# Spreading only the newly reached chunks in a graph kernel's segment sums

## The chip, the cores and the metric

The kernel runs on one core of one Trainium2 chip. The metric is the device time of one execution in microseconds (us). Engines are named as in the profile: PE (TensorE matmul), PEld (its weight load), DVE (VectorE), ACT (ScalarE), POOL (GpSimd), SP (SyncE); a name with q behind it (ACTq) is what that engine's queue does itself, such as issuing a DMA.

## The reference, cut to what matters

100,000 nodes with 64 features each and 50,000 edges (src, dst, a type out of 8, a weight). Four residual layers follow each other; in each, `h` is the normed and rectified `x`, and rows of `h` are gathered by one end of the edges and summed by the other:

```python
neigh = segment_sum(h[src], dst) / max(degree, 1)        # layer 0, twice
h = relu(h @ W_self + neigh @ W_neigh + b)
out1 = segment_sum(h[dst], src)                           # layer 1: summed by src
out2 = relu(sum_r segment_sum(h[src] @ W[r] * (type == r), dst) + h @ self.T)
out3 = segment_sum(h[src] * edge_weight, dst)             # layer 3
```

Each is added to `x`. All of it is float32.

## The kernel before, in words

**Sorting (`place_edges`).** Nodes are cut into NB = 196 blocks of 512 (128 partitions with C = 4 nodes each). Edges are ranked by destination block and again by source block; POOL scatters them into two tables in that order (L150), which come back to SBUF as `edges[a]`: T = 392 chunks of 128 edges, one edge a partition. Per edge the table holds the row to gather, minus the number of its target group of four nodes (field 1) and which of the four it is (field 2). Meanwhile PE and ACT make the first layer's products.

**Slots.** `slots(a)` (L402) turns the block starts into a list of slots. A slot belongs to one block and covers K = 3 consecutive chunks; a block with more chunks gets a second slot. Rows `ids` hold the slot's block numbers and first chunk, `keep` is 0 where a block starts anew and 1 where the sum goes on, and `base` is the block's first group of nodes, in one column a slot. `iters[a]` is the number of rounds of U = 4 slots that the loops run.

**Phases.** `phase` (L489) is run five times: A and B (layer 0, destination sort), C (layer 1, source sort), D (layer 2, by relation, destination sort), E (layer 3, destination sort). In each, POOL gathers all 392 chunks into `far`, one indirect DMA a chunk (L676), in groups of G = 8; `landed` counts groups that have arrived. Every engine goes through the slots in a written order: `steps` calls the stages of a list one after the other for slot n plus a lead, and the body of the loop holds four slots. A stage is never passed by a later one on its engine.

For each slot:

- The place matrix says which edge goes to which of the block's 128 groups. In A, B and D, DVE makes it in one instruction (L861). In C and E (`chained`), DVE makes three differences, chunk field plus `base`, into `rel` (`relate`, L852, eight slots ahead), and ACT forms three distances with them as bias (L760) and a clipped 1 - distance (L765).
- The spread (L870, five slots ahead, on DVE) multiplies each gathered row with a mask of four, so that it stands in the columns of its node: K x C x 64 = 768 elements a partition (780 in A, which also counts degrees). It waits for the sum of the slot two back (`spread` and, outside C and E, `place` have two buffers) and, once in four slots, for `landed`.
- PE adds the K products place x spread into PSUM (L702; the profile shows six passes). In C and E the old `x` is added first (L700).
- DVE adds the running sum of the block (`add_up`, L934), and the rest differs: A has degrees, mean (L951), own row (L959), transposes (L715), dense product (L722, L724); B has the mean, own row and the sum with `x` (L970); C norms the gathered rows by groups (L880 to L901) and the result by pairs of slots (L986 to L1011), with ACT's squares and roots (L771, L776, L795, L799); D turns the gathered rows by relation (L912, L735, L744, L787, L920) and has the block's own product (L715, L806, L696); E norms the gathered rows by groups.
- Stores: ACT issues them in A, B, C and E (L636, L639; in C also the normed rows, L649), after loading the block's number from `ids` into a register (L632, L647); SP in D. SP fetches blocks (L658).

The wait of the spread and its place on DVE, before the change:

```python
                w, c = before(u, r, 2)
                until(dve, summed[w], c)
```

Of the kernel before, what the change touches and what calls it, by code (L numbers as in the profile page):

```python
# [13 lines left out]
NCH = T + K  # L14
# [5 lines left out]
SMAX = NB + -(-5 * T // 6)  # L20
# [5 lines left out]
FREED = 1024  # L26
FAR = 1.0e6
# [36 lines left out]
def place_edges(nc, io, keepers):  # L64

    with ExitStack() as ctx:
# [25 lines left out]
        s_i, e_i, first_i = (sb(n, [128, NB + 1], i32) for n in ("s_i", "e_i", "first_i"))  # L92
        first, nwin, stretched, nslot, shifted, floor_, slot0, slot1 = (
            sb(n, [128, NB]) for n in ("first", "nwin", "stretched", "nslot", "shifted", "floor", "slot0", "slot1"))
        cols = sb("cols", [128, 6, J])
        aux = sb("aux", [128, 8, J])
        aux_i = sb("aux_i", [128, 3, J], i32)
# [24 lines left out]
        def _(sp):  # L122
# [11 lines left out]
            for a in range(2):  # L134
                sp.dma_start(edges[a][:, 0:T, :].rearrange("p t w -> p (t w)"),
                             io["tab"][a].rearrange("(p t) w -> p (t w)", t=T)).then_inc(edges_in, 16)
# [146 lines left out]
        def _(dve):  # L283
# [11 lines left out]
            for a in range(2):  # L295
                link(v.memset(edges[a][:, T:NCH, :], 0.0))
                v.memset(edges[a][:, T:NCH, 1:2], FAR)
# [104 lines left out]
            def slots(a):  # L402

                link(v.tensor_copy(s_i[:, :], srow[a][:, 0:NB + 1]))
                link(v.tensor_scalar(e_i[:, :], srow[a][:, 0:NB + 1], 127.0, None, ALU.add))
                link(v.tensor_scalar(first_i[:, :], s_i[:, :], 7, None, ALU.logical_shift_right))
                link(v.tensor_scalar(e_i[:, :], e_i[:, :], 7, None, ALU.logical_shift_right))
                v.tensor_copy(first[:, :], first_i[:, 0:NB])
                link(v.tensor_tensor(nwin[:, :], e_i[:, 1:NB + 1], first_i[:, 0:NB], ALU.subtract))
                link(v.tensor_scalar(nwin[:, :], nwin[:, :], 1.0 / K, 1.0 / K, ALU.mult, ALU.add))  # L410
                link(v.tensor_scalar(nwin[:, :], nwin[:, :], ROUND, ROUND, ALU.add, ALU.subtract))
                link(v.tensor_scalar(nwin[:, :], nwin[:, :], 1.0, None, ALU.max))
                link(v.tensor_scalar(stretched[:, :], nwin[:, :], 2.0, None, ALU.is_gt))
                link(v.scalar_tensor_tensor(out=nslot[:, :], in0=stretched[:, :], scalar=1.0, in1=nwin[:, :], op0=ALU.add, op1=ALU.mult))

                link(v.tensor_scalar(s_i[:, 0:NB], first[:, :], 2.0, None, ALU.add))
                link(v.tensor_scalar(s_i[:, 0:NB], s_i[:, 0:NB], 1, None, ALU.logical_shift_right))
                link(v.tensor_copy(floor_[:, :], s_i[:, 0:NB]))
                link(v.tensor_scalar(floor_[:, :], floor_[:, :], -3.0, 0.0, ALU.add, ALU.max))
# [13 lines left out]
                for j in range(J):  # L433
                    for k, table in ((1, slot0), (2, first), (3, nwin)):
                        link(v.scalar_tensor_tensor(out=junk[0][:, 0:NB], in0=iota[:, 0:NB], scalar=cols[:, 0, j:j + 1],
                                                    in1=table[:, :], op0=ALU.is_equal, op1=ALU.mult, accum_out=aux[:, k, j:j + 1]))
                ends, at, chunk, wins, many, left, odd, real = (aux[:, k, :] for k in range(8))
                link(v.tensor_tensor(at, pidx[:, :], at, ALU.subtract))
                link(v.tensor_scalar(many, wins, 2.0, None, ALU.is_gt))
                link(v.scalar_tensor_tensor(out=real, in0=many, scalar=1.0, in1=wins, op0=ALU.add, op1=ALU.mult))  # L440
                link(v.tensor_tensor(real, at, real, ALU.is_ge))
                link(v.tensor_copy(aux_i[:, 0, :], at))
                v.tensor_scalar(aux_i[:, 1, :], aux_i[:, 0, :], 1, None, ALU.bitwise_and)
                link(v.tensor_scalar(aux_i[:, 2, :], aux_i[:, 0, :], 1, None, ALU.logical_shift_right))
                v.tensor_copy(odd, aux_i[:, 1, :])
                link(v.tensor_copy(left, aux_i[:, 2, :]))
                link(v.tensor_tensor(odd, odd, many, ALU.mult))
                link(v.tensor_tensor(real, real, odd, ALU.max))
                link(v.tensor_tensor(left, left, at, ALU.subtract))
                link(v.tensor_tensor(left, left, many, ALU.mult))  # L450
                link(v.tensor_tensor(left, left, at, ALU.add))
                link(v.scalar_tensor_tensor(out=chunk, in0=left, scalar=float(K), in1=chunk, op0=ALU.mult, op1=ALU.add))
                link(v.tensor_scalar(chunk, chunk, float(T), None, ALU.min))
                link(v.tensor_scalar(left, chunk, -1.0, float(T), ALU.mult, ALU.add))
                link(v.tensor_tensor(left, left, real, ALU.mult))
                v.tensor_tensor(cols[:, 2, :], chunk, left, ALU.add)
                v.tensor_scalar(cols[:, 3, :], cols[:, 4, :], -1.0, 1.0, ALU.mult, ALU.add)
# [14 lines left out]
                for half in range(2):  # L472
                    dve.wait_ge(rows_made, 2 * a + half + 1)
                    for f, out in enumerate((ids[a][:, 0, :], ids[a][:, 1, :], ids[a][:, 2, :]) if half == 0 else (keep[a][:, :], ids[a][:, 3, :], base[a][:, :])):
# [707 lines left out]
```

## Time and profile before

| | |
|---|---|
| median of 3 runs | 4785.03 us (4775.88 to 4788.97) |
| profiled execution | 4764.45 us, span 4762.6 us |
| mean granted TensorE clock | 0.894 |
| busy in the span | DVE 3852.9, PE 3394.0, POOL 3229.0, PEld 2445.2, ACT 1457.5 us |
| spreads of A | 1158.0 to 1811.4 us |
| spreads of B | 1840.7 to 2446.1 us |
| spreads of C | 2487.3 to 3282.9 us |
| spreads of D | 3330.6 to 4117.8 us |
| spreads of E | 4169.1 to 4754.9 us |

A view by lines shows a group of instructions with count, busy time and mean duration, then the idle time of the engine ahead of them and what ended it. In a timeline each row has start, duration, engine, line, operation and output<-inputs, and in brackets the idle time before it with its releaser; "issue" means that the engine waited for nothing that the profile shows. Matmuls overlap, so their durations add up to more than the time they take.

### The profile page before, as it was taken

The page shows a single profiled execution, that of the slowest core. Times are in us where ns is not written, and L with a number is a line of the kernel's source. Part 1 is how long each engine was busy: PE and PEld are TensorE (multiplying, and loading weights), DVE is VectorE, ACT ScalarE, POOL GpSimd, SP SyncE. Part 2 cuts the span into 40 slices and gives each one's busy share as a digit, 9 for nine tenths or more (in the row PEclk, how much of TensorE's full clock was granted, in tenths as well). Part 3 has the DMA queues.
Part 4 walks back from the last instruction along what each step waited for, and adds up shares of the span by engine and source line. Part 5 has one row for each costly group of instructions (what it writes and reads, how often), then busy time and mean ns, then how long its engine had stood idle before and what let it go on. Part 6 is the DMA issues. An engine that isn't in the chain of part 4 may idle for free. (4 is left out here: it accounts for less than half of the span.)

```text
span 4762.6 us, 95567 instructions
## 1 busy us (share of the span) xinstructions
PE 3394.0 (71%) x16161; PEld 2445.2 (51%) x16161; DVE 3852.9 (81%) x9615; ACT 1457.5 (31%) x3623; POOL 3229.0 (68%) x2754
## 2 busy tenths in 40 slices
PE   4888888822999995555536555555999999467777
PEld 3444444411666663333324444444888888355556
DVE  6888887832999997999969888886888888477777
ACT  0222222200222220000005555553333333055556
POOL 2777777777888845777738888402888885277772
PEclk9777777766999998999979998997999999899999
DMA  1222222201555544555534444432444444244443
GB/s 41 90 87 92 90 94 85 85 11 50 150 147 150 148 140 120 158 159 161 163 92 122 123 123 123 116 102 83 118 122 123 123 122 117 83 107 116 112 117 115
DMA packets 536420, 533.49 MB, mean 112 GB/s; under 512 B 107794, under 2 KB 485906, under 8 KB 536340
## 3 DMA queue, kind: packets, MB, share of 16 engines
q1 hardware_dynamic: 255284, 252.16, 17.9%
q10 hardware_dynamic: 193248, 214.52, 13.1%
q0 software_dynamic: 87808, 66.01, 7.6%
q14 instruction: 62, 0.51, 0.0%
q8 instruction: 18, 0.29, 0.0%
HBM read 288.61 MB, written 243.70 MB: 112 GB/s over the span
## 5 line engine op out<-in xcount | busy, mean ns | idle before, releaser
L676 POOL DMA_INDIRECT far<-X,edges x784 | 910.5, 1161 | 433.0 <-issue 231.0
L676 POOL DMA_INDIRECT far<-Y,edges x784 | 918.5, 1172 | 331.0 <-issue 223.7
L676 POOL DMA_INDIRECT far<-H,edges x392 | 599.9, 1530 | 367.2 <-POOLq L47 248.1
L702 PE MATMUL B_ps_sum<-B_spread,B_place 128*128 128x256 f32 x1278 | 337.3, 402 | 297.4 <-DVE B_place L861 179.9
L150 POOL DMA_INDIRECT placed_dst<-load,row x392 | 400.8, 1022 | 189.1 <-issue 119.2
L150 POOL DMA_INDIRECT placed_src<-load,row x392 | 397.6, 1014 | 119.5 <-issue 119.5
L349 DVE SCALAR_TENSOR_TENSOR junk<-iota,blk,acc 128x208 f32<-128x208 f32 x784 | 332.7, 425 | 158.6 <-PE acc L211 136.8
L702 PEld LDWEIGHTS B_ps_sum<-B_spread,B_place 128*128 128x128 f32 x1278 | 231.4, 194 | 403.3 <-DVE B_place L861 236.7
L702 PE MATMUL A_ps_sum<-A_spread,A_place 128*128 128x260 f32 x1278 | 332.2, 396 | 142.6 <-DVE A_spread L870 135.0
L700 PE MATMUL C_ps_sum<-C_xb,ident 128*128 128x256 f32 x418 | 158.7, 465 | 369.1 <-issue 201.3
L702 PE MATMUL C_ps_sum<-C_spread,C_place 128*128 128x256 f32 x1254 | 346.7, 418 | 0.0
L702 PE MATMUL E_ps_sum<-E_spread,E_place 128*128 128x256 f32 x1278 | 332.5, 399 | 0.0
L702 PEld LDWEIGHTS A_ps_sum<-A_spread,A_place 128*128 128x128 f32 x1278 | 226.5, 190 | 193.5 <-issue 153.7
L702 PE MATMUL D_ps_sum<-D_spread,D_place 128*128 128x256 f32 x1278 | 312.5, 381 | 0.0
L700 PEld LDWEIGHTS C_ps_sum<-C_xb,ident 128*128 128x128 f32 x418 | 70.2, 210 | 458.0 <-issue 457.7
L191 PE MATMUL rows<-w_sage,turned 128*128 128x256 f32 x784 | 303.9, 524 | 0.0
L209 PE MATMUL acc<-block_hot,not_before 128*128 128x208 bf16 x782 | 230.9, 310 | 95.0 <-DVE junk L349 86.4
L700 PE MATMUL E_ps_sum<-E_xb,ident 128*128 128x256 f32 x426 | 148.5, 432 | 204.3 <-DVE E_spread L870 154.2
L702 PEld LDWEIGHTS C_ps_sum<-C_spread,C_place 128*128 128x128 f32 x1254 | 265.1, 211 | 44.2
L702 PEld LDWEIGHTS E_ps_sum<-E_spread,E_place 128*128 128x128 f32 x1278 | 257.8, 202 | 39.8
L812 ACT ACTIVATE A_made<-A_ps_mix 128x512 f32<-128x512 f32 x209 | 124.8, 597 | 463.9 <-PE A_ps_mix L724 463.9
L760 ACT ACTIVATE E_apart<-iota,E_rel 128x128 f32<-128x128 f32 x645 | 211.8, 391 | 150.1 <-issue 110.9
(250 smaller groups left out, 8251.7 us busy)
## 6 DMA issues: line engine op xcount, KB each, us to landing
D_hb<-H SPq DMA_DIRECT2D x216, 128.0 KB, 2.0
E_xb<-X SPq DMA_DIRECT2D x216, 128.0 KB
A_hb<-S SPq DMA_DIRECT2D x213, 128.0 KB, 2.2
B_hb<-S SPq DMA_DIRECT2D x213, 128.0 KB, 2.1
D_xb<-X SPq DMA_DIRECT2D x213, 128.0 KB
B_xb<-in_x SPq DMA_DIRECT2D x212, 128.0 KB
C_xb<-X SPq DMA_DIRECT2D x212, 128.0 KB
out_x<-E_agg ACTq DMA_DIRECT2D x210, 128.0 KB
```

Source lines behind the costliest of these rows:

```text
L150: nc.gpsimd.indirect_dma_start(out=io["tab"][a], out_offset=bass.IndirectOffsetOnAxis(ap=row[:, a, t:t + 1], axis=0), in_=load[a][:, t, :] ...
L191: mm = nc.tensor.matmul(out[:, k * 256:(k + 1) * 256], turned0[:, 2 * q + k, :], keepers["sage0"][:, :, :, :].rearrange("p c s d -> p (c s ...
L209: nc.tensor.matmul(acc[a][:, 0:NBP], not_before[:, :], hot[a][:, (c - 1) % G, :], start=False, stop=True, skip_group_check=True)
L349: v.scalar_tensor_tensor(out=junk[a][:, :], in0=iota[:, :], scalar=blk[a][:, bass.ds(t, 1)], in1=acc[a][:, 0:NBP], op0=ALU.is_equal, op1=A ...
L676: nc.gpsimd.indirect_dma_start(out=far[:, c, 0:D], out_offset=None, in_=io[rows_of][0:NB * BLK, :], in_offset=bass.IndirectOffsetOnAxis(ap ...
L700: nc.tensor.matmul(p[:, 0:W], ident[:, :], xb[:, u, :], start=True, stop=False)
L702: mm = nc.tensor.matmul(p[:, 0:sums], place[:, u % held, k, :], spread[:, u % 2, k, :, :].rearrange("p c d -> p (c d)"), start=(k == 0 and ...
L760: d = nc.scalar.activation(apart[:, u % 2, k, :], iota[:, 0:128], ACT.Abs, bias=rel[:, u, k:k + 1])
L812: nc.scalar.activation(made[:, u, :, :].rearrange("p s (c d) -> p c s d", d=D), ps_mix[u % 2][:, :].rearrange("p (c s d) -> p c s d", s=2, ...
```

## The change

A slot now spreads K - 1 = 2 chunks, those that it reaches first; as its first of three chunks it takes the second chunk of the slot before, whose spread is still in its buffer. `spread` and `place` have U = 4 buffers everywhere, and a spread waits for the sum of the slot three back. `slots` cuts blocks by newly reached chunks (two a slot, at least one slot a block); where a block's first chunk isn't shared with it, FAR is added to the first of three columns of `base`, so that it matches nothing. `keep` carries that mark (2 or 3) through the transposition and is cleared of it afterwards. The tables get two empty chunks in front instead of three behind, so chunk indices are shifted.

`base` has three columns a slot. The chunk fields are added to it in place once a sort: by `relate` in A for the destination sort and in C for the source sort. B, D and E read the differences from `base`. In C and E the bias of ACT's distances is read from `base` at a slot number held in a register; in A, B and D the place is a comparison of two tensors without the pointer scalar.

```diff
-NCH = T + K
+NCH = T + 1
-SMAX = NB + -(-5 * T // 6)
+SMAX = NB + NPAIR + 2
+BY_ACT = ("C", "E",)
...
+                v.tensor_copy(chunk0[:, :], e_i[:, 0:NB])
+                link(v.tensor_copy(chunk1[:, :], e_i[:, 1:NB + 1]))
+                link(v.tensor_tensor(nslot[:, :], chunk1[:, :], chunk0[:, :], ALU.subtract))
+                link(v.tensor_scalar(s_i[:, :], nslot[:, :], 1.0, None, ALU.add))
+                link(v.tensor_scalar(s_i[:, :], s_i[:, :], 1, None, ALU.logical_shift_right))
+                link(v.tensor_scalar(nslot[:, :], s_i[:, :], 1.0, None, ALU.max))
...
+                v.tensor_copy(base[a][:, :, 2], base[a][:, :, 1])
+                link(v.tensor_scalar(alone[:, :], keep[a][:, :], 2.0, None, ALU.is_ge))
+                v.scalar_tensor_tensor(out=base[a][:, :, 0], in0=alone[:, :], scalar=FAR, in1=base[a][:, :, 1], op0=ALU.mult, op1=ALU.add)
+                link(v.scalar_tensor_tensor(out=keep[a][:, :], in0=alone[:, :], scalar=-2.0, in1=keep[a][:, :], op0=ALU.mult, op1=ALU.add))
...
-        by_act = chained
+        relates = tag in ("A", "C")
+        by_act = tag in BY_ACT
-        place = sb(q("place"), [128, held, K, 128])
-        spread = sb(q("spread"), [128, 2, K, C, wide_d])
+        place = sb(q("place"), [128, U, K, 128])
+        spread = sb(q("spread"), [128, U, K - 1, C, wide_d])
...
                 for k in range(K):
-                    mm = nc.tensor.matmul(p[:, 0:sums], place[:, u % held, k, :], spread[:, u % 2, k, :, :].rearrange("p c d -> p (c d)"),
+                    rows = spread[:, (u - 1) % U, 1, :, :] if k == 0 else spread[:, u, k - 1, :, :]
+                    mm = nc.tensor.matmul(p[:, 0:sums], place[:, u, k, :], rows.rearrange("p c d -> p (c d)"),
...
             def placing(n, u, r):
-                until(act, related[u], r + 1)
+                if relates:
+                    until(act, related[u], r + 1)
                 for k in range(K):
-                    d = nc.scalar.activation(apart[:, u % 2, k, :], iota[:, 0:128], ACT.Abs, bias=rel[:, u, k:k + 1])
+                    d = nc.scalar.activation(apart[:, u % 2, k, :], iota[:, 0:128], ACT.Abs, bias=base[:, bass.ds(n, 1), k:k + 1].rearrange("p a k -> p (a k)"))
...
             def relate(n, u, r):
-                until(dve, placed[u], r)
-                v.tensor_scalar(rel[:, u, :], edges[:, bass.ds(c0, K), 1:2].rearrange("p k w -> p (k w)"), base[:, bass.ds(n, 1)], None, ALU.add).then_inc(related[u], 1)
+                window = base[:, bass.ds(n, 1), :].rearrange("p a k -> p (a k)")
+                v.tensor_tensor(window, edges[:, bass.ds(c0, K), 1:2].rearrange("p k w -> p (k w)"), window, ALU.add).then_inc(related[u], 1)
...
-                w, c = before(u, r, 2)
+                w, c = before(u, r, 3)
                 until(dve, summed[w], c)
-                if not chained:
-                    v.scalar_tensor_tensor(out=place[:, u % 2, :, :], in0=edges[:, bass.ds(c0, K), 1:2].to_broadcast([128, K, 128]), scalar=base[:, bass.ds(n, 1)],
-                                           in1=behind[:, :].unsqueeze(1).to_broadcast([128, K, 128]), op0=ALU.add, op1=ALU.is_equal).then_inc(placed[u], 1)
+                if not by_act:
+                    if relates:
+                        until(dve, related[u], r + 1)
+                    v.tensor_tensor(place[:, u, :, :], base[:, bass.ds(n, 1), :].rearrange("p a k -> p (a k)").unsqueeze(2).to_broadcast([128, K, 128]),
+                                    behind[:, :].unsqueeze(1).to_broadcast([128, K, 128]), ALU.is_equal).then_inc(placed[u], 1)
...
-                rows = far[:, bass.ds(c0, K), 0:wide_d].unsqueeze(2).to_broadcast([128, K, C, wide_d])
-                picks = hot[:, bass.ds(c0, K), :].unsqueeze(3).to_broadcast([128, K, C, wide_d])
-                v.tensor_tensor(spread[:, u % 2, :, :, :], rows, picks, ALU.mult).then_inc(spread_made[u], 1)
+                rows = far[:, bass.ds(c0, K - 1), 0:wide_d].unsqueeze(2).to_broadcast([128, K - 1, C, wide_d])
+                picks = hot[:, bass.ds(c0, K - 1), :].unsqueeze(3).to_broadcast([128, K - 1, C, wide_d])
+                v.tensor_tensor(spread[:, u, :, :, :], rows, picks, ALU.mult).then_inc(spread_made[u], 1)
...
-                steps(dve, [(add_up, 3), (clamp, 3), (add_own, 2), (invert, 3), (average, 3), (spreading, 5)])
+                steps(dve, [*([(relate, 8)] if relates else []), (add_up, 3), (clamp, 3), (add_own, 2), (invert, 3), (average, 3), (spreading, 5)])
```

## Rows read from the trace of the kernel before

**Rows 1.** The page, busy us (share of the span) and instructions of each engine

```profile
PE 3394.0 (71%) x16161; PEld 2445.2 (51%) x16161; DVE 3852.9 (81%) x9615; ACT 1457.5 (31%) x3623; POOL 3229.0 (68%) x2754
```

**Rows 2.** One line's view, L870: count, ns min/median/max, first and last start us

```profile
L870 DVE TENSOR_TENSOR A_spread<-far,A_hot x213: 955/962/972, 1158.0 to 1811.4; 128x780 f32 x107
L870 DVE TENSOR_TENSOR B_spread<-far,B_hot x213: 940/947/990, 1840.7 to 2446.1; 128x768 f32 x107
L870 DVE TENSOR_TENSOR D_spread<-far,D_hot x213: 946/950/954, 3330.6 to 4117.8; 128x768 f32 x107
L870 DVE TENSOR_TENSOR E_spread<-far,E_hot x213: 905/952/991, 4169.1 to 4754.9; 128x768 f32 x107
L870 DVE TENSOR_TENSOR C_spread<-far,C_hot x209: 946/950/998, 2487.3 to 3282.9; 128x768 f32 x105
```

**Rows 3.** Timeline of PE in A: start us, duration us, engine, line, operation

```profile
1262.99 0.38 PE L715 MATMUL A_ps_turn<-ident,A_whole_sum 128*128 128x128 f32 x2
1263.22 1.55 PE L702 MATMUL A_ps_sum<-A_spread,A_place 128*128 128x260 f32 x6
...
1265.99 0.38 PE L715 MATMUL A_ps_turn<-ident,A_whole_sum 128*128 128x128 f32 x2
```

**Rows 4.** Windows of L676 (gathers of B, of E): stretch, length, POOL busy (count)

```profile
1812.00:2376.00 564.00, 438.83 (x392) 0.96 0.54 153
...
4125.00:4687.00 562.00, 435.62 (x392) 0.91 0.40 107
```

**Rows 5.** Timelines in B and D, between them D's gathers in L676's view

```profile
2200.64 0.41 DVE L959 TENSOR_TENSOR B_whole_sum<-B_mean,B_hb 128x256 f32<-128x256 f32 x1
2200.77 1.10 POOL L676 DMA_INDIRECT far<-Y,edges  x1 [0.30 <-issue]
2200.97 0.60 DVE L861 SCALAR_TENSOR_TENSOR B_place<-edges,base,B_behind 128x384 f32<-128x384 f32 x1
...
2201.50 0.95 DVE L870 TENSOR_TENSOR B_spread<-far,B_hot 128x768 f32 x1
2202.18 1.09 POOL L676 DMA_INDIRECT far<-Y,edges  x1 [0.30 <-issue]
...
L676 POOL DMA_INDIRECT far<-H,edges x392: 940/947/2487, 3292.8 to 4009.7; - x196
...
3702.09 0.61 DVE L861 SCALAR_TENSOR_TENSOR D_place<-edges,base,D_behind 128x384 f32<-128x384 f32 x1
...
3702.18 2.19 POOL L676 DMA_INDIRECT far<-H,edges  x1 [0.30 <-issue]
...
3702.61 0.95 DVE L870 TENSOR_TENSOR D_spread<-far,D_hot 128x768 f32 x1
```

**Rows 6.** Timeline of ACT and DVE in C, four slots apart, and one instruction between

```profile
2893.63 0.30 ACT L776 ACTIVATE C_st<-C_st,eps 128x8 f32<-128x8 f32 x1 [3.12 <-issue]
...
2898.52 0.20 DVE L896 RECIPROCAL C_edge_st<-C_edge_st 128x8 f32<-128x8 f32 x1 [0.74 <-ACT C_edge_st L799]
...
2909.05 0.30 ACT L776 ACTIVATE C_st<-C_st,eps 128x8 f32<-128x8 f32 x1 [3.12 <-issue]
```

**Rows 7.** Window of D (PE, PEld, DVE, ACT, POOL busy), and DVE's wait in its timeline

```profile
3400.00:4000.00 600.00, 564.15 (x3841) 505.91 (x3840) 511.83 (x1120) 208.84 (x641) 502.48 (x321) 1.00 0.43 122
...
3704.11 0.69 DVE L912 TENSOR_TENSOR D_by_kind<-far,D_kind 128x512 f32 x1 [0.55 <-PE D_ps_kind L735]
```

**Rows 8.** Lines of DVE from 4690 to 4750 us, in E behind its gathers

```profile
L870 DVE TENSOR_TENSOR E_spread<-far,E_hot 128x768 f32 x29 | 27.5, 949 | 0.7 <-DVEq L905 0.5 <-issue 0.3
...
L852 DVE TENSOR_SCALAR E_rel<-edges,base 128x3 f32 x29 | 6.4, 222 | 0.3
```

**Rows 9.** The chain that ended last, shares by line

```profile
by line: ACT E_apart L760 0.5%; issue 0.3%; ACTq L639 0.2%; ACTq L632 0.2%; ACT E_place L765 0.1%; PE E_ps_sum L702 0.0%; DVE E_spread L870 0.0%; PE E_ps_sum L700 0.0%; ACTq L61 0.0%; ACTq L614 0.0%; ACT E_edge_sq L795 0.0%; ACTq L608 0.0%;
```

**Rows 10.** L787's view: register operations of ACT's queue in D

```profile
L787 ACTq FUSED_REGOPS  x352: 74/74/103, 3369.9 to 4026.2; - x176
```

**Rows 11.** Waits: who waited for whom, us in total, times, longest

```profile
DVE far L1015 <- PEq L47: 108.7, 1, 108.7
```

More of the change, by code:

```diff
@@ L91, in place_edges @@
         row = sb("row", [128, 2, T], i32)
-        s_i, e_i, first_i = (sb(n, [128, NB + 1], i32) for n in ("s_i", "e_i", "first_i"))
-        first, nwin, stretched, nslot, shifted, floor_, slot0, slot1 = (
-            sb(n, [128, NB]) for n in ("first", "nwin", "stretched", "nslot", "shifted", "floor", "slot0", "slot1"))
+        s_i, e_i = sb("s_i", [128, NB], i32), sb("e_i", [128, NB + 1], i32)
+        chunk0, chunk1, joined, nslot, shifted, floor_, slot0, slot1 = (
+            sb(n, [128, NB]) for n in ("chunk0", "chunk1", "joined", "nslot", "shifted", "floor", "slot0", "slot1"))
+        alone = sb("alone", [128, SROOM])
         cols = sb("cols", [128, 6, J])
         aux = sb("aux", [128, 8, J])
-        aux_i = sb("aux_i", [128, 3, J], i32)
+        aux_i = sb("aux_i", [128, 1, J], i32)
         it_i = sb("it_i", [128, 1], i32)
@@ L295, in _ @@
             for a in range(2):
-                link(v.memset(edges[a][:, T:NCH, :], 0.0))
-                v.memset(edges[a][:, T:NCH, 1:2], FAR)
+                link(v.memset(edges[a][:, 0:2, :], 0.0))
+                v.memset(edges[a][:, 0:2, 1:2], FAR)
             dve.wait_ge(iota_made, 2)
@@ L410, in slots @@
[L410 to L414, printed above, removed]
@@ L433, in slots @@
                 for j in range(J):
-                    for k, table in ((1, slot0), (2, first), (3, nwin)):
+                    for k, table in ((1, slot0), (2, chunk0), (3, chunk1), (4, joined)):
                         link(v.scalar_tensor_tensor(out=junk[0][:, 0:NB], in0=iota[:, 0:NB], scalar=cols[:, 0, j:j + 1],
                                                     in1=table[:, :], op0=ALU.is_equal, op1=ALU.mult, accum_out=aux[:, k, j:j + 1]))
-                ends, at, chunk, wins, many, left, odd, real = (aux[:, k, :] for k in range(8))
+                ends, at, came, went, both, odd, left = (aux[:, k, :] for k in range(7))
@@ L453, in slots @@
[L453 to L457, printed above, removed]
+                link(v.scalar_tensor_tensor(out=came, in0=at, scalar=2.0, in1=came, op0=ALU.mult, op1=ALU.add))
@@ L458, in slots @@
+                link(v.tensor_tensor(came, came, went, ALU.min))
+                v.tensor_scalar(cols[:, 2, :], came, -1.0, 0.0, ALU.add, ALU.max)
+                link(v.tensor_tensor(both, both, cols[:, 4, :], ALU.mult))
+                link(v.scalar_tensor_tensor(out=both, in0=both, scalar=2.0, in1=cols[:, 4, :], op0=ALU.mult, op1=ALU.add))
+                v.tensor_scalar(cols[:, 3, :], both, -1.0, 3.0, ALU.mult, ALU.add)
                 link(v.scalar_tensor_tensor(out=cols[:, 4, :], in0=cols[:, 0, :], scalar=float(-NB - U), in1=cols[:, 4, :], op0=ALU.add, op1=ALU.mult))
@@ L816, in _ @@
             if relational:
-                steps(act, [(kinds_evacuate, 13, "pair"), (evacuate, 6), (receive, 12, "pair")])
+                steps(act, [(kinds_evacuate, 13, "pair"), (evacuate, 6), (receive, 12, "pair"), *([(placing, 7)] if by_act else [])])
             elif norm:
@@ L918, in choose @@
                 for k in range(2):
-                    row = far[:, bass.ds(m * 2 + k, 1), 0:D].rearrange("p k d -> p (k d)")
-                    c = v.scalar_tensor_tensor(out=row, in0=ps_msg[u % 2][:, k * 128 + D:(k + 1) * 128], scalar=upper[:, bass.ds(m * 2 + k, 1)], in1=row,
+                    row = far[:, bass.ds(m * 2 + k + 1, 1), 0:D].rearrange("p k d -> p (k d)")
+                    c = v.scalar_tensor_tensor(out=row, in0=ps_msg[u % 2][:, k * 128 + D:(k + 1) * 128], scalar=upper[:, bass.ds(m * 2 + k + 1, 1)], in1=row,
                                                op0=ALU.mult, op1=ALU.add)
```

103 lines of the change are left out of this document (46 added, 57 removed).

## The prediction

> **What bounds the kernel now.** The page comes first: DVE is busy 81% of the span, PE 71%, POOL 68% [rows 1]. Shares over five phases with different limits settle nothing, so the next view is the spreads' line, whose first and last starts give each phase's length [rows 2]: A 653 us for 213 slots (3.08 us a slot), B 605 (2.86), C 796 for 209 (3.83), D 787 (3.71), E 586 (2.76). Then each phase is asked what ends last.
>
> A: DVE has no idle time in the timeline, but PE is just as full: six L702 passes, L722, L724 and L715 follow each other without a gap. From L702 at 1263.22 to L715 at 1265.99 are 2.77 us, and the L715 before took 0.23 to its L702 [rows 3], so PE's floor is 3.00 us.
>
> B: DVE is hardly idle, 2.80 us a slot in a quiet stretch. But POOL is level with it. A slot needs two gathers (392 in 564 us, 1.44 each, [rows 4]). A gather alone takes 0.94 us and 0.30 lies between two [rows 5], so 1.25 is the least. The rest is DVE's doing: the gather at 2202.18 starts inside the spread of 2201.50 to 2202.45 and ends 0.82 after the spread's end [rows 5]; 0.82 and not 0.94, so the first 0.12 need no lock. The same fits wherever a gather starts inside a DVE instruction with two tensors from SBUF (L870, L861, L951, L959, L970 and the edge operations L885, L901); none starting in a reduction, in L934 (which reads PSUM) or in L852 is stretched. From the last gather at 2376 to the last spread at 2446 [rows 2] are 25 slots at DVE's 2.80.
>
> C: DVE looks like the bound, but its L896 waits 0.74 us for ACT once in four slots, while ACT's L776 has "issue" before it, no engine [rows 6]. From 2893.63 to 2909.05 ACT's queue goes round four slots in 15.42 us (3.86 a slot, the phase's pace): three distances, their dependent L765, slot numbers loaded, DMAs issued, and it waits for nobody. C is bound by ACT's queue.
>
> D: PE is busy 564 of 600 us, and DVE idles 0.55 us in every slot before L912, waiting for PE [rows 7]. PE is the bound.
>
> E: gathers run until 4687 (392 in 562 us, 1.43 each, [rows 4]). What comes after runs at 2.07 us a slot (29 in 60 us, [rows 8]), which is ACT's queue again: L760 and the queue's L632 and L639 fill the chain of waits there [rows 9]. From 4687 to the last spread at 4754.9 that is 33 slots.
>
> **The change part by part.** Slots: counted from the drawn edges by the old and the new rule, 207 become 208 for the destination sort and 201 become 203 for the source sort. Rounded up to fours that is 52 and 51 rounds both times, so the slot count costs nothing; one more slot would cost a round, 2.8 x 4 = 11 us in each of four phases.
>
> Spread: 768 elements take 0.947 us and 256 (L959) 0.41 [rows 2, 5], so 256 elements are 0.27 and a spread of 512 takes 0.68. Place (L861, 0.60, [rows 5]) loses its pointer scalar: on the line between the rows of 256 and 768, 384 elements cost 0.55; the other end is 0.60 as now. I take 0.55. L852's relating (three elements, 0.22 us, [rows 8]; 0.14 on the chain, as a DVE instruction starts 0.08 before its predecessor ends: 2200.97 against 2201.05, [rows 5]) goes from E, stays in C and comes into A. The saving on DVE is 0.27 + 0.06 in B and D, 0.33 - 0.14 = 0.19 in A, 0.27 in C, 0.40 in E.
>
> What of it lies on the path:
> A: DVE falls below PE's 3.00, which stays: 212 x 0.08 = 17. Ends: 0 (the extra 0.08 is PE's own) and 21 (0.10 a slot).
> B: DVE falls to 2.47, below two free gathers (2.49), so POOL bounds it. What is won is shorter waits of the gathers. Now a gather has 439/392 = 1.119 us, 0.175 over the free 0.944. If gathers arrive at random, an instruction of length d costs (d - 0.12)^2/2 per slot: spread 0.342, place 0.119, three of 0.414 together 0.130, sum 0.591 / 2.86 = 0.207, of which 85% is measured. After: 0.158 + 0.092 + 0.130 = 0.380 / 2.76 = 0.138, times 0.85 = 0.117. Gain 0.058 x 392 = 23 us. The 25 slots behind run on DVE alone: 25 x 0.33 = 8. B gains 31. Ends: 8 (gathers unchanged), 76 + 8 = 84 (all free).
> C: nothing. DVE's 0.27 makes its wait before L896 longer. The bias of the three distances now has a register in its address; L787, which has such operands, shows a register operation of 74 ns ahead of each [rows 10]. Behind L776 or L771 the engine is still busy and the first one hides; I take +1. Ends: -56 (209 x 0.267, were DVE the bound) and +46 (209 x 3 x 0.074).
> D: nothing. PE does the same matmuls in the same order; DVE's idle 0.55 becomes 0.88. Ends -5 and +5.
> E: excess now 436/392 - 0.944 = 0.167. By the same sum four spreads (4 x 0.346) and two edge operations of 512 elements, priced like the new spread (2 x 0.158), give 1.70 per 11.4 us = 0.149, factor 1.12. After: 6 x 0.158 = 0.95 per 10.9 = 0.087, times 1.12 = 0.098. Gain 0.069 x 392 = 27. The removed relating buys nothing, DVE isn't the bound there. The 33 slots behind are ACT's; no ACTIVATE runs ahead of their distances, so a register operation shows: 33 x 0.1 = +3. Ends for E: -74 and +7.
> Sorting: between its last slot table and A's first instruction DVE stands idle for 108.7 us [rows 11], while POOL's placing scatters end: that covers every edit there (J 5 to 4, narrower copies, the new columns of `base`), a few us each way. Its PE work, the first memset and the wider buffering (a spread now waits for the slot three back, not two) cost or give nothing, as neither PE nor DVE waited there.
>
> Sum: -17 - 31 + 1 + 0 - 27 + 3 = -71 us. The profiled execution took 4764.45 us (span 4762.6), so it would take 4693. The median of the runs is 4785, 21 above it, and I keep that distance: 4714.
>
> **A rule weighed.** In D the gather of 3702.18 starts 0.1 us into a place that ends at 3702.70, yet it ends at 3704.37, 0.81 behind the end of the following spread [rows 5]: it waited for both. The Trainium skill (SBUF — State Buffer, section "SBUF: two separate sides") calls the shared port pair an exclusive lock held for the whole instruction, the other side blocked until then. By that rule the gather would have been free at 3702.70; by the row the lock passes from one instruction to the next. By the rule B's gain stands; by the row the slower rival below is possible.
>
> **The rivals.**
> 1. The lock passes from place to spread in A and B as in D (slower). Now most of their gathers start in the spread or in L959 and wait for one instruction. The gather of 2200.77 starts in L959, ends 0.82 after it and is not held by the place [rows 5]. The new place has no pointer scalar, which may be what let that gather in, and rhythms shift. D's gathers come to 717/392 = 1.83 us [rows 5]; less half of the 0.33 saved, 1.67. A: 392 x 1.67 + 75 = 730 against 678 (+52); B: 655 + 64 = 719 against 636 (+83). With E: 4785 + 135 - 24 + 1 = 4897. It decides from a mean gather of about 1.53 us in A and B. Against it: 0.3 us less to pass through, and a DVE that now waits for gathers leaves them alone. Chance 0.08.
> 2. The gathers' pace doesn't follow DVE (a free rhythm locks to something else). Then only PE's slack in A and the 25 slots of B pay: 4785 - 17 - 8 + 4 = 4764. Chance 0.17.
> 3. More is won: the gathers run nearly free (1.29 instead of 1.38 and 1.36) and C is partly DVE's after all (20 us): B 31 + 35, E 27 + 27, A 17, so 4785 - 157 + 4 = 4632. For it: B's DVE has less than one gather pair of work. Chance 0.17.
> 4. ACT's queue in C and in E's end pays 0.22 us a slot for the addresses: +46 + 7, so 4785 - 75 + 53 = 4763. Chance 0.1.
> 5. The change doesn't do what it says: one round more than counted, +45: 4758. Chance 0.03.
> The forecast has the remaining 0.45.
>
> **How the numbers follow.** The likeliest case gives 4714. The range 4625 to 4772 takes in rivals 2, 4 and 5 and the middle of 3 and leaves out 1. What can be told from no change is 0.3%, 14 us, above 4771 and below 4799. Faster: 0.45 + 0.15 + 0.17 + 0.06 + 0.02 = 0.85. Same: 0.07, from the upper parts of 2, 4 and 5. Slower: 0.08, rival 1.
>
> **What would show it.** A's slots at 3.00 with PE gapless; gathers in B and E at about 1.38 and 1.36 us each, with DVE now waiting for landings in B; C at 3.86 a slot, its wait before L896 grown to about 1 us; D at 3.75 in its middle; L870 at 0.68, the place at 0.55. The forecast is wrong if C shortens by more than 20 us or lengthens, or if gathers of B exceed 1.44.

## The result

| | median, us | runs |
|---|---|---|
| kernel before | 4784.67 | 11 (4775.57 to 4791.33) |
| kernel after | 4763.11 | 11 (4757.17 to 4773.88) |

The ratio is 0.9955, with a 95% interval of 0.9946 to 0.9965. The change makes the kernel 21 us faster, side by side in this series. The forecast was 71 us. The sign was right and the size was not, so the question is where 50 us went.

The profiled execution of after has a span of 4762.2 us, its runs' median. Before's profiled execution, with a span of 4762.6 us, was 20 us below its own median. The two profiles therefore show no difference in all, and the phases have to be compared one by one. The spreads' line in the trace of after, with count, ns min/median/max, and first and last start, answers [rows 2]:

```profile
L870 DVE TENSOR_TENSOR A_spread<-far,A_hot x213: 686/693/702, 1164.5 to 1780.8; 128x520 f32 x107
L870 DVE TENSOR_TENSOR B_spread<-far,B_hot x213: 678/689/735, 1811.1 to 2472.4; 128x512 f32 x107
L870 DVE TENSOR_TENSOR D_spread<-far,D_hot x213: 683/689/692, 3356.7 to 4144.1; 128x512 f32 x107
L870 DVE TENSOR_TENSOR E_spread<-far,E_hot x213: 640/686/723, 4195.0 to 4754.4; 128x512 f32 x107
L870 DVE TENSOR_TENSOR C_spread<-far,C_hot x209: 679/684/708, 2513.1 to 3309.1; 128x512 f32 x105
```

Last start less first start:

| phase | before [rows 2] | after | difference | forecast |
|---|---|---|---|---|
| A | 653.4 | 616.3 | -37 | -17 |
| B | 605.4 | 661.3 | **+56** | -31 |
| C | 795.6 | 796.0 | 0 | +1 |
| D | 787.2 | 787.4 | 0 | 0 |
| E | 585.8 | 559.4 | -26 | -24 |

Every spread became 0.27 us shorter, and B became longer. The page of after shows the saving on DVE and nothing of that loss (compare [rows 1]; DVE 3852.9 has become 3514.3, while PE and ACT stand still):

```profile
PE 3403.8 (71%) x16137; PEld 2469.3 (52%) x16137; DVE 3514.3 (74%) x9598; ACT 1459.8 (31%) x3623; POOL 3077.8 (65%) x2754
```

POOL fell over the whole, but not in B. The gathers' line in the 400 us from 1900 to 2300, first before, then after (length, POOL busy with the count, granted clock, DMA share, GB/s):

```profile
1900.00:2300.00 400.00, 315.18 (x279) 0.98 0.56 160
```

```profile
1900.00:2300.00 400.00, 323.51 (x252) 0.88 0.50 144
```

Before, a gather came every 1.43 us, now every 1.59. So B waits for its rows. The view of waits, 1811 to 2473, shows who waited for whom, with total, times and longest:

```profile
DVE B_spread L870 <- POOLq L677: 120.7, 36, 19.7
```

In the kernel before (1840 to 2446) the same wait was small:

```profile
DVE B_spread L870 <- POOLq L681: 28.1, 5, 19.6
```

The timeline of after in B says why (start, duration, engine, line, operation):

```profile
2110.24 1.10 POOL L672 DMA_INDIRECT far<-Y,edges  x1 [0.30 <-issue]
...
2111.50 0.42 DVE L959 TENSOR_TENSOR B_whole_sum<-B_mean,B_hb 128x256 f32<-128x256 f32 x1
2111.64 2.17 POOL L672 DMA_INDIRECT far<-Y,edges  x1 [0.30 <-issue]
2111.84 0.55 DVE L861 TENSOR_TENSOR B_place<-base,B_behind 128x384 f32<-128x384 f32 x1
...
2112.31 0.69 DVE L870 TENSOR_TENSOR B_spread<-far,B_hot 128x512 f32 x1
```

The gather of 2111.64 starts 0.14 us into L959, which ends at 2111.92. It ends at 2113.81, which is 0.81 behind the end of the *spread* (2113.00). It was held over three instructions. Before, the gather of 2200.77 started at the same place in L959 and got through at its end [rows 5]. To count such gathers I took, over the trace of each kernel, those whose end lies 0.82 us behind the end of a later instruction than the one in which they started. In B of before there are 10, in B of after 105 of 392: 70 held over L959, place and spread, 35 over L959 and place.

### The profile page after: what moved, and what is told of

It is laid out like the page before. It is cut to its first block and busy times, and to the rows that moved or that the text cites. A ratio compares the mean times of both kernels' runs of the same rounds, so it can differ in the third digit from the quotient of the medians.

```text
span 4762.2 us, 96046 instructions
## 1 busy us (share of the span) xinstructions
PE 3403.8 (71%) x16137; PEld 2469.3 (52%) x16137; DVE 3514.3 (74%) x9598; ACT 1459.8 (31%) x3623; POOL 3077.8 (65%) x2754
## 5 line engine op out<-in xcount | busy, mean ns | idle before, releaser
L672 POOL DMA_INDIRECT far<-X,edges x784 | 836.2, 1067 | 509.2 <-POOLq L48 270.8
L672 POOL DMA_INDIRECT far<-H,edges x392 | 516.3, 1317 | 414.7 <-POOLq L48 295.4
L699 PE MATMUL B_ps_sum<-B_spread,B_place 128*128 128x256 f32 x1278 | 378.6, 440 | 312.2 <-issue 147.6
L699 PEld LDWEIGHTS B_ps_sum<-B_spread,B_place 128*128 128x128 f32 x1278 | 258.1, 216 | 432.6 <-issue 256.6
L699 PE MATMUL A_ps_sum<-A_spread,A_place 128*128 128x260 f32 x1278 | 318.0, 385 | 155.3 <-DVE A_spread L870 154.2
L699 PE MATMUL C_ps_sum<-C_spread,C_place 128*128 128x256 f32 x1254 | 358.0, 429 | 0.0
L912 DVE TENSOR_TENSOR D_by_kind<-far,D_kind 128x512 f32 (+1 forms) x196 | 135.6, 692 | 187.2 <-PE D_ps_kind L732 168.0
L758 ACT ACTIVATE E_apart<-iota,base 128x128 f32<-128x128 f32 x645 | 211.8, 391 | 144.6 <-issue 143.7
```

What stands on the lines that cost most here:

```text
L672: nc.gpsimd.indirect_dma_start(out=far[:, c + 1, 0:D], out_offset=None, in_=io[rows_of][0:NB * BLK, :], in_offset=bass.IndirectOffsetOnAxi ...
L699: mm = nc.tensor.matmul(p[:, 0:sums], place[:, u, k, :], rows.rearrange("p c d -> p (c d)"), start=(k == 0 and not relational and not chai ...
L758: d = nc.scalar.activation(apart[:, u % 2, k, :], iota[:, 0:128], ACT.Abs, bias=base[:, bass.ds(n, 1), k:k + 1].rearrange("p a k -> p (a k)"))
L912: v.tensor_tensor(by_kind[:, u % 2, :, :].rearrange("p k (r d) -> p k r d", d=D), far[:, bass.ds(m * 2 + 1, 2), 0:D].unsqueeze(2).to_broad ...
```

## The experiments

Theory 1, from here on: the place instruction decides. It used to add `base` through a pointer scalar and is now a plain tensor_tensor. Gathers that start in L959 are held on through it. Theory 2: the form doesn't matter; the shorter spread shifted the rhythm so that gathers fall into L959 more often.

**1. B's place with a pointer scalar again.** `nought` is a column of zeros, so place computes the same; all else is after.

```
 if tag == "B":
-    v.tensor_tensor(place, differences, behind, ALU.is_equal)
+    v.scalar_tensor_tensor(out=place, in0=differences, scalar=nought[:, 0:1],
+                           in1=behind, op0=ALU.add, op1=ALU.is_equal)
```

> B's place instruction (L861 of after) is again a scalar_tensor_tensor with a pointer scalar (a column of zeros); its length and its values are the same. Theory 1 (form of the instruction): in after, gathers that start in L959 are held on through L861 and L870 because place has become a plain tensor_tensor with two SBUF operands; with the pointer scalar a held gather gets through at the end of L959 as it did before. Then B's gathers go back from 1.56 us each (32 per 50 us) to about 1.40 or less (36 or more per 50 us), B from 661 to 590-610 us, the total to 4695-4710. Theory 2 (rhythm: the shorter spread and the changed waits make DVE's instructions fall back to back, whatever their form): gathers stay at 1.5-1.6, B at 640-670, total 4750-4775.

Measured: 0.9797 of before [0.9771, 0.9823], medians 4669 against 4768. The spreads' line in B, and the gathers between 1900 and 2300:

```profile
L875 DVE TENSOR_TENSOR B_spread<-far,B_hot x213: 679/692/759, 1812.4 to 2371.0; 128x512 f32 x107
```

```profile
1900.00:2300.00 400.00, 307.65 (x304) 1.00 0.61 174
```

B takes 558.6 us, 103 less than in after. The gathers come every 1.32 us, and one alone was held over more than one instruction. Theory 1 holds in direction, and both of its numbers were too modest: I had looked for 1.40 and 590 to 610. Alone this run doesn't exclude theory 2, since the rhythm is another one too; the next two runs bear on that. The place itself is slower in this form (0.62 us against 0.55), and the phase is far faster.

The granted clock in these windows is a trap. It is 0.88 in after's B and 1.00 here, which looks like a reason for a slow B. But it is PE that this clock belongs to, and in B it waits for DVE: in after 95.6 us for place and 65.7 for the spread. The 120.7 us above are DVE waiting for gathers.

**2. The same with an immediate zero** in place of `nought`.

```
-scalar=nought[:, 0:1]
+scalar=0.0
```

> As b_pointer, but the added scalar of B's place is an immediate zero, not a column in SBUF. If it is the pointer operand (a third source) that lets a held gather through, the gathers stay held as in after: B about 660, total as after, some 0.996 of before. If it is any scalar_tensor_tensor in place of tensor_tensor, B is at 559 as in b_pointer, total 0.979-0.980 of before. I give the second 0.6, since L934 and L970, which are of that form, hold nothing on in after either.

Measured: 0.9970 [0.9959, 0.9982]; 250 gathers in the 400 us:

```profile
1900.00:2300.00 400.00, 324.14 (x250) 0.88 0.49 145
```

and in the timeline

```profile
2109.00 0.42 DVE L964 TENSOR_TENSOR B_whole_sum<-B_mean,B_hb 128x256 f32<-128x256 f32 x1
2109.14 2.17 POOL L672 DMA_INDIRECT far<-Y,edges  x1 [0.31 <-DMA far<-Y,edges]
2109.34 0.55 DVE L863 SCALAR_TENSOR_TENSOR B_place<-base,B_behind 128x384 f32<-128x384 f32 x1
...
2109.81 0.69 DVE L875 TENSOR_TENSOR B_spread<-far,B_hot 128x512 f32 x1
```

The same picture as after: 103 gathers held on, B at 657.7 us. So the opcode doesn't help. What differs from experiment 1 is the third operand from SBUF, which also costs 0.06 us of length. The two come together in every run, so none tells which of them lets the gather in. I had given the opcode 0.6 and was wrong.

**3. The kernel before with the plain place in B.** It leaves out the addition of `base` in B. Its place therefore matches edges of the first block alone and the result is another; instructions and their sizes are those of before.

```
-v.scalar_tensor_tensor(place, in0=edges, scalar=base, in1=behind, add, is_equal)
+v.tensor_tensor(place, edges, behind, ALU.is_equal)
```

> The kernel before with B's place instruction as a plain tensor_tensor of two SBUF operands; the addition of base is left out, so B picks other rows than it should, at the same number of instructions and elements. Theory 1 (the form of place decides whether a held gather gets through at the end of L959): gathers of B held over L959, place and spread, here 0.96 us long, B at 4 or less gathers per 6.3 us, 690-740 us instead of 605-613, total 80-130 us above before. Theory 2 (the form is not what decides): B's gathers as before, B at 595-620, total within 10 us of before or a little below it, since place is 0.06 us shorter.

Measured: 1.0147 [1.013, 1.0163], 74 us slower, with B at 701.5 us:

```profile
L873 DVE TENSOR_TENSOR B_spread<-far,B_hot x213: 942/952/964, 1847.2 to 2548.7; 128x768 f32 x107
```

with these gathers in the 400 us:

```profile
1900.00:2300.00 400.00, 328.26 (x236) 0.85 0.47 136
```

This is the loss by itself, on a kernel without the rest of the change: 101 gathers held on, 1.70 us per gather. The total came out just under the 80 to 130 that I had put down.

It is also the run that sets the form apart from the rhythm. In most kernels the gathers start at one point of L959 (in experiment 1: L964), 0.131 to 0.158 us behind its start. Of those that do, counted over B in each trace:

| kernel | let in at its end | held on |
|---|---|---|
| before (pointer scalar in place) | 145 | 8 |
| before, second profile (experiment 4) | 133 | 21 |
| experiment 1 (pointer scalar) | 45 | 0 |
| experiment 3 (before, plain place) | 12 | 100 |
| after (plain place) | 3 | 96 |
| experiment 2 (immediate scalar) | 5 | 95 |
| experiment 8, pointer / immediate ahead of place | 46 / 15 | 0 / 0 |

The same start within the same instruction, and what comes next decides. Over all starts in that instruction it is no different: with the pointer scalar 9 of 173, 25 of 168 and (experiment 1) 0 of 138 are held on, without it 100 of 124 in experiment 3, 105 of 113 in after and 103 of 119 in experiment 2. Theory 2 has a share in experiment 1's size all the same: there most gathers fall elsewhere (92 of 138 start later in L964), as the rhythm is free of the long holds.

**4. The kernel before once more.**

> The kernel before once more, for a second profile. Its first profiled execution, 4764.5 us, was 20 us under the median of its timed runs while after's was at its own median, so the phases of the two profiles add up to no gain where the timed runs show 21 us. Theory: the phase that scatters is B, whose period switches between 56 and 61 us per 20 slots in the first profile; a slower execution has more of the 61s, and A, C, D and E within 3 us of the first profile. Rival: a phase that the change makes faster (A) is the one that differs between executions, so that the gain of A is understated by the first profile.

Measured: span 4784.6. The first of these two lines is its B, the second its A:

```profile
L870 DVE TENSOR_TENSOR B_spread<-far,B_hot x213: 942/956/973, 1845.3 to 2468.0; 128x768 f32 x107
L870 DVE TENSOR_TENSOR A_spread<-far,A_hot x213: 956/964/972, 1161.4 to 1816.1; 128x780 f32 x107
```

B takes 622.7 us instead of 605.4; A (654.7), C (794.9), D (787.8) and E (586.2) are within 1.5 us of the first profile. So B is what scatters, and with it the gathers held on: 25 here, 10 in the first profile. Before's B in experiment 7 has 16, and 613.2 us. Against this execution the change gives A -38, B +39, C +1, D 0, E -27, together -25, with A beginning 3 us later: -22, as the spans (4784.6 and 4762.2) have it, and 21 in the timed runs. Of the 20 us that I carried along as a constant distance between profile and runs, B's scatter is 17.

The scatter also limits what the 21 us say. In the three later series the medians of before were 4768.2, 4783.2 and 4762.8 us, the last as low as after's 4763.1, and after itself wasn't timed again. The ratios in these experiments are each against the before of their own series; the lengths of phases carry the argument, not the totals.

**5. A's saving given back.** After with one small instruction ahead of each spread of A (0.20 us long; it starts 0.08 before the place ends, so 0.12 on the chain).

```
+if tag == "A":
+    v.tensor_scalar(pad[:, u, :], iota[:, 0:96], 1.0, None, ALU.mult)
 v.tensor_tensor(spread[:, u, :, :, :], rows, picks, ALU.mult)
```

> After with one more VectorE instruction of about 0.27 us ahead of each spread of A, which gives back the time that the shorter spread saves there. After's A runs at PE's own 2.91 us per slot (PE busy 400.00 of 400 us). Theory 1: A's gain of 37 us was DVE's path and PE's waiting for the spread; with the padding A returns to 645-660 us and PE's block of six passes to 1.55 us, total 30-40 above after. Theory 2: A is PE's alone, and PE became faster by itself (the block of six at 1.48): A stays within 5 us of 616, with DVE still under 100% busy.

Measured: 1.0039 [1.0025, 1.0054], 0.84% above after. The spreads of A, and the window 1300 to 1700 (PE, PEld, DVE, ACT, POOL busy, granted clock):

```profile
L874 DVE TENSOR_TENSOR A_spread<-far,A_hot x213: 684/693/700, 1161.1 to 1816.8; 128x520 f32 x107
```

```profile
1300.00:1700.00 400.00, 389.56 (x1677) 270.69 (x1676) 372.21 (x1162) 112.44 (x258) 295.30 (x276) 1.00 0.52 150
```

A is back at 655.7 us, where before has 653.4 and 654.7. The same window of after reads:

```profile
1300.00:1700.00 400.00, 400.00 (x1785) 285.08 (x1784) 374.69 (x1098) 119.45 (x274) 294.16 (x276) 1.00 0.55 158
```

After's A is full on PE, 400.00 of 400. With the padding PE has 10 us to spare, and neither it nor DVE (372.21) is full. The two run in step, and DVE's chain from place to spread is in the loop; 0.12 us more on that chain cost 0.18 us per slot. Why it cost more than its length stays open. The gathers' count is 276 in both, so A's gain did not come through them.

**6. B's place by ScalarE**, as C and E do it.

```
-BY_ACT = ("C", "E",)
+BY_ACT = ("B", "C", "E",)
```

> B's place is made by ScalarE (two instructions, as in C and E), so DVE's train in B is one instruction shorter. Theory 1 and 2 alike expect fewer held gathers, since an instruction of 0.55 us is gone between L959 and the spread: gathers at 1.33-1.40 as in E (37.7 per 50 us), B at 565-600, total 4695-4725. If instead L959 and the spread, now neighbours, pass the hold on as well, gathers stay at 1.5 or more and B over 630. If ScalarE's chain (about 2.1 us per slot) or its waits set the pace, the gathers are fast but POOL waits, B between 600 and 640.

Measured: 0.9784 [0.9758, 0.981], B from 1808.2 to 2375.7, 567.5 us. L959 and the spread are now neighbours, both with two tensors from SBUF, and still 9 gathers only are held over both. Taking place away works as well as mending it. This run tells nothing between the theories.

**7. C's stores of normed rows on SP's queue**, in after and in before (two kernels, one edit).

```
-steps(act, [..., (placing, 7), *of_edges, (store(act), 2), (store_normed(act), 0)])
+steps(act, [..., (placing, 7), *of_edges, (store(act), 2)])
 steps(sp, [..., (fetch_block x, x_ahead),
+           (store_normed(sp), 0)])
```

> After, with C's stores of normed rows issued by SP's queue in place of ScalarE's. Theory 1 (C is bound by what ScalarE's queue does: four stores at about 1.1 us in 15.4 us): C falls from 796 us to DVE's own 3.35-3.5 us per slot, 670-720 us, total 4670-4690. Theory 2 (C is bound by DVE or by the rows' transfers): C stays within 10 us of 796 and the total within 10 us of 4763.

> Before, with the same move of C's normed stores to SP's queue. Theory 1: C becomes bound by DVE, whose spread is longer here by 0.22 us in each of about 200 slots: C at 720-770, that is some 45 us longer than in the same move made on after; so the change is worth about 45 us in C once ScalarE's queue is relieved, and 0 while it isn't. Theory 2 (something else sets C): the same C in both, near 796.

Measured: 0.9760 [0.9733, 0.9788] in after, 0.9892 [0.9865, 0.9918] in before. C in the one and the other:

```profile
L871 DVE TENSOR_TENSOR C_spread<-far,C_hot x209: 680/684/700, 2513.8 to 3208.3; 128x512 f32 x105
```

```profile
L871 DVE TENSOR_TENSOR C_spread<-far,C_hot x209: 947/951/959, 2494.4 to 3236.3; 128x768 f32 x105
```

694.5 and 741.9 us, against 796 in both kernels as they were. That settles two things. C was bound by what ScalarE's queue issues. And the shorter spread is worth 47 us in C (0.23 us a slot), which after doesn't get because the queue stands before it.

**8. A small instruction ahead of B's place**, which stays the plain tensor_tensor; once with a pointer scalar, once with an immediate one.

```
+if tag == "B":
+    v.tensor_scalar(small[:, u, :], iota[:, 0:4], nought[:, 0:1], None, ALU.mult)   # or 0.0
 v.tensor_tensor(place, differences, behind, ALU.is_equal)
```

> After with B's place left as tensor_tensor and a tensor_scalar of 4 elements ahead of it, whose scalar is a column in SBUF. If any instruction with a pointer scalar lets the held gather in at its start, gathers that start in L959 are held over L959 alone, as in b_pointer; DVE has about 0.2 us more per slot: B at 570-600. If it has to be place itself, B at 690-710 (661 and the extra instruction).

> The same with an immediate scalar: the inserted instruction has one SBUF input and no pointer. If only the pointer lets a gather in, the hold is passed on through it, B at 670-710. If a gather gets in ahead of any instruction that has not two full SBUF inputs, B is as in b_small_pointer, 570-600.

Measured, one run each: 4672.6 and 4658.6 us beside 4762.8 for before, B at 573.4 and 560.4 us. The second kernel's timeline:

```profile
2115.15 0.41 DVE L963 TENSOR_TENSOR B_whole_sum<-B_mean,B_hb 128x256 f32<-128x256 f32 x1
2115.29 1.11 POOL L673 DMA_INDIRECT far<-Y,edges  x1 [0.30 <-issue]
2115.49 0.16 DVE L861 TENSOR_SCALAR B_small<-iota 128x4 f32<-128x4 f32 x1
2115.56 0.55 DVE L865 TENSOR_TENSOR B_place<-base,B_behind 128x384 f32<-128x384 f32 x1
```

The gather starts 0.14 us into L963, as the one in experiment 2 did, and ends at 2116.40, 0.84 behind L963's end at 2115.56: held once. One gather of 392 is held over place and spread. An instruction that does nothing useful and takes 0.16 us removes 100 us from a phase. The pointer isn't needed for that; an instruction with a single SBUF input in the train will do. Of my two theories for the immediate form the second held, with a B 10 us below its 570 to 600.

The Trainium skill (SBUF — State Buffer, "Who interferes with whom") has a VectorE instruction with two SBUF inputs contend with a GpSimd instruction that reads SBUF, and one with at most one SBUF input not, as long as it runs outside VectorE's two-port modes. The trace fits: the gather gets in at the 0.16 us instruction, which has one. In which mode that instruction ran no run here shows.

**9. Both mends together**: experiment 1's place and experiment 7's stores.

> After with both mends: B's place with a pointer scalar, and C's normed stores on SP's queue. The phases are independent in every profile so far (C's length is the same whatever B's), so the gains of b_pointer (B 661 to 559) and c_sp (C 796 to 694) should add: 0.995 of before, less 101 and 102 us of about 4770, is 0.953 to 0.955 of before. If C's stores and B's mend got at the same time, only one would show, 0.975.

Measured: 0.9568 [0.9553, 0.9584], 4552.1 against 4762.8 us. In its profile A takes 616.5, B 559.1, C 693.0, D 787.8 and E 553.2 us. The phases add, as expected; the timed ratio is 0.2% above the range that I had named. This version beats both kernels, 211 us below before and by the ratios 3.9% below after.

**10. E's stores on SP's queue too.**

```
-steps(act, [(placing, 7), *of_edges, (store(act), 2)])
+steps(act, [(placing, 7), *of_edges])
 steps(sp, [...,
+           (store(sp), 2)])
```

> As best, and E's stores are issued by SP's queue too. Theory 1 (E's last 33 slots are bound by ScalarE's queue at 2.09 us per slot, the slots before by the gathers): E shorter by 33 times up to 0.3 us, 5 to 12 us. Theory 2 (E's tail waits for the transfers or for PE's chain, 1.75 us per slot and more): within 3 us of best.

Measured: 0.9584 [0.9571, 0.9597]. The median is 10 us above that of experiment 9; the two intervals overlap, so what is clear is that nothing was gained. The waits from 4470 to 4530 us, first of 9, then of 10:

```profile
ACT E_apart L761 <- issue: 16.8, 26, 1.1
DVE E_agg L940 <- DMA out_x<-E_agg: 15.2, 14, 1.6
```

```profile
DVE E_agg L943 <- DMA out_x<-E_agg: 26.4, 19, 1.9
```

ScalarE's waits for issue are gone, and adding up waits longer for the stores' landings: 26.4 us instead of 15.2. E's tail was not ScalarE's alone, as I had read it from the chain of waits [rows 9]. E is 559.0 us instead of 553.2, so neither theory had it: the one said 5 to 12 us shorter, the other within 3. Most of the rest is A, 621.7 instead of 616.5, whose last quarter ran slower in this execution. What decides that stays open.

## Why the prediction was off

**Right.** The spread takes 0.69 (0.68 was said), the place 0.55 (0.55), relating three elements 0.16 (0.22). No round was added. C stayed (+0.4): ScalarE's L774 in after goes round four slots in 15.46 us, against 15.42 in [rows 6]; DVE's saving became a new wait of 0.95 us, and the one before L896 stayed at 0.73:

```profile
2893.09 0.20 DVE L896 RECIPROCAL C_edge_st<-C_edge_st 128x8 f32<-128x8 f32 x1 [0.73 <-ACT C_edge_st L797]
2895.75 0.30 ACT L774 ACTIVATE C_st<-C_st,eps 128x8 f32<-128x8 f32 x1 [2.87 <-issue]
...
2906.75 0.69 DVE L997 TENSOR_REDUCE C_st<-C_sq 128x8 f32<-128x512 f32 x1 [0.95 <-ACT C_sq L769]
...
2911.21 0.30 ACT L774 ACTIVATE C_st<-C_st,eps 128x8 f32<-128x8 f32 x1 [2.87 <-issue]
```

I had said that the wait before L896 would grow to about 1 us; it is another wait that grew. Experiment 7 shows both the cause and the price that I had put at -56 as an end (47). D stayed, with PE busy to the same hundredth as in [rows 7] and DVE's wait for it grown:

```profile
3400.00:4000.00 600.00, 564.15 (x3840) 505.99 (x3840) 459.91 (x1120) 209.88 (x641) 452.04 (x337) 1.00 0.44 123
```

and in the page's costliest groups (busy, mean ns, idle before; 168.0 us of it for PE, 0.88 a slot as forecast, where before has 108.5)

```profile
L912 DVE TENSOR_TENSOR D_by_kind<-far,D_kind 128x512 f32 (+1 forms) x196 | 135.6, 692 | 187.2 <-PE D_ps_kind L732 168.0
```

E's gathers came at 1.34 us (1.36 said; 526.7 us from the first start at 4158.1 to the last at 4684.8, for 392), which gives the 26 us. The start: DVE's wait in [rows 11] is 126.1 us now and 111.4 in the second profile of before; A began between 1154.7 and 1165.3 in the kernels that have the change, so nothing can be told from that.

**Wrong, B (-31 said, +56 or +39).** The failing step is "What is won is shorter waits of the gathers", with its sum over single instructions. That sum lets a gather wait for the one instruction in which it starts. It priced 392 gathers at 1.38 us, and they came at 1.59. Rival 1 had the mechanism: "The new place has no pointer scalar, which may be what let that gather in". Experiments 1 to 3 show that clause to be the cause. It acts in B alone, though: none of the gathers in A's slots was held over two instructions, before or after; A's L959 is followed by L943, which has one SBUF input. So its +135 was too much and its 0.08 too little. My argument against it, that there are 0.3 us less to pass through, weighed the wrong thing. How long the train is matters less than whether it has a gap: experiment 8 makes the train longer and wins 100 us.

Of the two readings in "A rule weighed", B did what the row of D showed: a gather is held over several instructions in a row, and doesn't get in at the end of the first. The other term of B held: from the last gather's start to the last spread are 63.8 us, 71.4 before, 8 us less as forecast. The whole loss is in the gathers, 620.7 us from first to last start where before has 556.9.

Had place kept its third operand, B would have gone from between 605 and 623 us down to 559. The forecast's -31 was too small for that case, and rival 3's gathers at 1.29 came near (1.32).

**Wrong, A (-17 said, -37).** The mis-sized term is "212 x 0.08 = 17", from a floor of 3.00 us for PE read in [rows 3]. After's A runs at 2.91:

```profile
1499.93 1.48 PE L699 MATMUL A_ps_sum<-A_spread,A_place 128*128 128x260 f32 x6
...
1502.85 1.48 PE L699 MATMUL A_ps_sum<-A_spread,A_place 128*128 128x260 f32 x6
```

The block of six passes takes 1.48 us, where [rows 3] have 1.55. The padded kernel of experiment 5 has both, and the longer one is the one with an idle time ahead:

```profile
1499.79 1.55 PE L700 MATMUL A_ps_sum<-A_spread,A_place 128*128 128x260 f32 x6 [0.19 <-issue]
1502.78 1.48 PE L700 MATMUL A_ps_sum<-A_spread,A_place 128*128 128x260 f32 x6
```

So the block shows 0.07 us more when it comes straight behind its operand, and the 3.00 of [rows 3] held such a block. Its spread is this one, which ends at 1263.12, 0.10 us ahead of the block at 1263.22:

```profile
1262.16 0.96 DVE L870 TENSOR_TENSOR A_spread<-far,A_hot 128x780 f32 x1
```

It is so throughout. In A of before all 210 such blocks of the trace start 0.10 us behind the end of a spread and take 1.55 us; in after 209 of 210 start 0.4 to 1.4 us behind one and take 1.48. A timeline without gaps on PE was no proof of a floor, PE was following DVE. With 0.175 instead of 0.08 us a slot the term would have been 37. That figure has some scatter itself: A takes 616 us in six of the profiles with the change, and 621.7, 625.1 and 627.5 in those of experiments 10, 1 and 2, where more of the blocks take 1.55 us again (12, 25 and 28).

**The sum.** Against the second profile of before the terms are -38, +39, +1, 0 and -27, and +3 for A's start: -22, where -17, -31, +1, 0 and -24 were forecast. With A at its forecast -17 the sum would have been about 0. That the forecast had the sign right is luck in this sense: a gain that it had put too small made up for a loss that it had put as a gain.

## What to carry over

When an engine's queue is held up by another engine's instructions, don't price the wait by the single instruction in which it begins. Look in the timeline for gathers held over two, and ask which instruction of the train lets them in; an edit that removes a "needless" operand or a small instruction can close that gap, and a 0.16 us instruction can open it. A gapless engine isn't at its floor as long as what feeds it is just as full: ask what the block takes where its operand was early. And where two profiles of one kernel differ from its runs' median, find the phase that scatters before carrying the distance as a constant.

## What the runs showed of the hardware that I had not expected

- A gather issued by POOL that starts in a DVE instruction with two SBUF tensors can be held on over the ones behind it (2.17 us over L959, place and spread, 0.94 free). From L959 into place this happens where place is plain or has an immediate scalar (96 and 95 of about 100 gathers), rarely with a pointer scalar (0 of 45 to 21 of 154), and for none of the 61 where an instruction with one SBUF input stands between.
- It needs a certain start as well: in after, none of the gathers that start in L959 outside of 0.131 to 0.158 us is held on, but for 9 in its last 0.1 us, for which 0.12 us after the start place is running already. In before it isn't bound to that start: the 16 of experiment 7 start 0.173 to 0.189 us into it, where none of the 105 that start at 0.131 to 0.158 is held on.
- That is not the whole rule. From place into spread, the same two forms in both phases, no gather is held on in A (0 of 85) and 112 of 158 are in D of after; in D of the other kernels with that form it is from 2 of 121 (experiment 10) to 104 of 154, without a change in D's length. In D of before, whose place has the pointer scalar, 178 of 179 are. From L951 into L959, both plain, none of the 41 that start before L959 does is held in B; L959 reads what L951 writes. What tells these apart wasn't tried. In experiment 6 it was 9 of 24 from L959 into the spread.
- Place with a pointer scalar takes 0.62 us, with an immediate one 0.55, in the same opcode.
